# A factorization-machine tower: another order of pairs in the first chunk's layer 1

**Profile.** How to read it: one execution, slowest core, us unless ns; L and a number is a source line. 1 busy time by engine, 2 the same in 40 slices (tenths; PEclk the granted TensorE clock), 3 DMA queues, 4 the chain that set the end, 5 groups by cost and what they waited for, 6 DMA issues and landing times.

```text
span 955.7 us, 12000 instructions
## 1 busy us (share of the span) xinstructions
PE 926.0 (97%) x3166; PEld 596.2 (62%) x3166; DVE 894.2 (94%) x826; ACT 587.8 (62%) x708; POOL 747.9 (78%) x514
## 2 busy tenths in 40 slices
PE   2789999999999999999999999999999999999999
PEld 1356666666666666666666666666666666666665
DVE  1789999999999999999999999999999999999981
ACT  2466666666666566666666666666566666656654
POOL 6788889888888979888888888888988888865520
PEclk9999999999999999999999999999999999999999
DMA  6845544544554455345434544553454355444000
GB/s 197 328 149 195 174 138 175 189 153 149 195 193 135 157 189 186 129 181 194 162 141 181 189 154 148 194 191 131 164 189 177 133 186 194 160 145 173 1 0 1
DMA packets 44847, 153.37 MB, mean 160 GB/s; under 512 B 10040, under 2 KB 23096, under 8 KB 28569
## 3 DMA queue, kind: packets, MB, share of 16 engines
q1 hardware_dynamic: 34600, 147.97, 41.5%
q0 software_dynamic: 8192, 2.11, 2.6%
q10 hardware_dynamic: 2032, 3.02, 0.9%
HBM read 148.87 MB, written 4.20 MB: 160 GB/s over the span
## 4 chain that ended last, share of the span: by engine, by line
PE 94%; POOL 2%; DMA 1%; issue 1%; DVE 1%; ACT 1%; SPq 0%; ACTq 0%; DVEq 0%; POOLq 0%
PE banks L858 79%; PE banks L868 11%; POOL gathered L421 1%; PE banks L945 1%; PE banks L882 1%; PE banks L874 1%; DMA xsh<-x_scratch 1%; POOL plow L432 1%; PE banks L953 0%; PE banks L884 0%; DMA base_sb<-in_field_base 0%; DMA gathered<-in_tables,rows_now 0%; DVE whole L714 0%; DVE pfull L714 0%; DMA x_scratch<-gathered 0%
## 5 line engine op out<-in xcount | busy, mean ns | idle before, releaser
L432 POOL TENSOR_TENSOR plow<-pfull,phigh 128x1024 fp32r<-128x1024 f32 x192 | 456.4, 2393 | 101.9 <-ACT phigh L548 101.0
L421 POOL DMA_INDIRECT gathered<-in_tables,rows_now x256 | 246.0, 961 | 67.3 <-issue 57.1
L858 PE MATMUL banks<-whole,w_whole 128*128 128x512 f32 x640 | 295.3, 592 | 0.2 <-DVE whole L714 0.2
L548 ACT CAST phigh<-pfull 128x1024 fp32r<-128x1024 f32 x192 | 201.3, 1048 | 98.7 <-DVE pfull L714 97.1
L548 ACT CAST dhigh<-banks 128x1024 fp32r<-128x1024 f32 x160 | 162.2, 1014 | 143.0 <-DVE banks L714 142.0
L714 DVE TENSOR_TENSOR pfull<-xsh,banks 128x1024 f32<-128x1024 f32 x192 | 232.6, 1212 | 0.0
L714 DVE TENSOR_TENSOR banks<-xsh,banks 128x1024 f32<-128x1024 f32 x160 | 195.9, 1225 | 14.0 <-ACT banks L525 12.9
L858 PE MATMUL banks<-phigh,w_high 128*128 128x512 f32 x384 | 190.3, 496 | 6.7 <-POOL plow L432 6.7
L723 DVE TENSOR_TENSOR dlow<-banks,dhigh 128x1024 fp32r<-128x1024 f32 x160 | 194.9, 1218 | 1.1 <-ACT dhigh L548 1.1
L714 DVE TENSOR_TENSOR whole<-xsh,banks 128x1024 f32<-128x1024 f32 x160 | 194.0, 1213 | 0.6 <-ACT banks L525 0.6
L858 PEld LDWEIGHTS banks<-whole,w_whole 128*128 128x128 f32 x640 | 120.8, 189 | 104.8 <-issue 93.5
(11 more groups left out here) (60 smaller groups left out, 591.4 us busy)
## 6 DMA issues: line engine op xcount, KB each, us to landing
xsh<-x_scratch SPq DMA_DIRECT2D x127, 1024.0 KB, 6.3
xall<-x_scratch SPq DMA_DIRECT2D x31, 256.0 KB, 3.0
gathered<-in_tables,rows_now POOLq DMA_INDIRECT x256, 3.5
x_scratch<-gathered SPq DMA_DIRECT2D x126, 32.0 KB, 1.5
xsh<-x_scratch SPq DMA_DIRECT2D x2, 512.0 KB, 5.5
wt_sb<-in_wt SPq DMA_DIRECT2D x2, 512.0 KB
pfull<-in_w_split ACTq DMA_DIRECT2D x1, 768.0 KB, 4.8
pfull<-in_w_split ACTq DMA_DIRECT2D x1, 640.0 KB, 6.1
```

Of the source, the lines that this page charges most:

```text
L421: pool.indirect_dma_start(out=gathered[s][:, n * EMBED:(n + 1) * EMBED], out_offset=None, in_=tables, in_offset=bass.IndirectOffsetOnAxis( ...
L432: nc.gpsimd.tensor_tensor(plow[k][:, :, :], pfull[:, k, :, :], phigh[k][:, :, :], ALU.subtract).then_inc(low["P"], 1)
L548: nc.scalar.copy((phigh if kind == "P" else dhigh)[k][:, :, :], full).then_inc(high[kind], 1)
L858: last = nc.tensor.matmul(y, w, z, start=start and m == 0, stop=stop and m == len(terms) - 1)
```

**Timings so far.**

- median of three runs: 958.08 us (957.82 to 958.11)
- the profiled execution: 957.55 us
- its span: 955.7 us
- TensorE (PE) busy: 926.0 us, 97%
- VectorE (DVE) busy: 894.2 us, 94%
- GpSimd (POOL) busy: 747.9 us, 78%
- ScalarE (ACT) busy: 587.8 us, 62%

**Task.**

```python
e = jnp.stack([tbl_f[ids[:, f]] for f in range(32)], axis=1)     # 1024 x 32 x 16
x0 = h = e
for i in range(3):
    z = (x0[:, :, None, :] * h[:, None, :, :]).reshape(B, F * G, E)
    y = relu(einsum('oc,bce->boe', Ws[i], z) + bs[i][None, :, None])   # 128 maps
    x_keep, h = (y, y) if i == 2 else (y[:, :64, :], y[:, 64:, :])
    xs.append(x_keep)
z = jnp.sum(jnp.concatenate(xs, axis=1), axis=2)
h = jnp.concatenate([z, dense_ctx], axis=1)
h = jnp.maximum(h @ W_top1 + b_top1, 0.0)
h = jnp.maximum(h @ W_top2 + b_top2, 0.0)
y = h @ W_top3
```

**Patch.** All of it acts in chunk 0. The products of layer 1 are made in the order 0, 3, 2, 1, 4, 6, 7, 5 (before 2, 6, 0, 1, 3, 4, 5, 7) and contracted in the order 2, 0, 3, 6, 1, 4, 5, 7 (before 2, 6, 0, 1, 3, 4, 5, 7). ScalarE rounds pairs 0, 3, 1, 4, 7, 5. DVE takes the low part of pair 1 after six products (before four). GpSimd does the four gathers for two chunks ahead behind its four low parts (before one of them stood between the second and the third). Blocks of the first chunk are loaded in the order 1, 2, 3 (before 1, 3, 2).

```diff
-FIRST_MADE = [2, 6, 0, 1, 3, 4, 5, 7]
-FIRST_USE = [2, 6, 0, 1, 3, 4, 5, 7]
-FIRST_LOADS = [1, 3, 2]
+FIRST_MADE = [0, 3, 2, 1, 4, 6, 7, 5]
+FIRST_USE = [2, 0, 3, 6, 1, 4, 5, 7]
...
-                for b in FIRST_LOADS:
+                for b in range(1, BLOCKS):
                     load_tiles(0, 0, b * BLOCK, BLOCK, xsh_loaded[0][b])
...
+                early = 0 if starts_at_zero(c) else 1
                 take_low(1, c, s, 0)
                 take_low(1, c, s, 3)
-                gather_two(half, 1)
+                gather_two(half, early)
                 take_low(1, c, s, 4)
                 take_low(1, c, s, 7)
-                gather_two(half + 1, 3)
+                gather_two(half + early, half - early)
...
-                for g in (0, 1, 3, 4, 5):
+                for g in (0, 3, 1, 4) if first else (0, 1, 3, 4, 5):
                     take_high(1, c, s, g)
                 if not last:
                     copy_x(c + 1, b, next_turn)
                 take_high(1, c, s, 7)
+                if first:
+                    take_high(1, c, s, 5)
...
-                order = FIRST_MADE if first else MADE[1]
-                layer1(c, s, turn, order[0:4])
+                order, n = (FIRST_MADE, 6) if first else (MADE[1], 4)
+                layer1(c, s, turn, order[:n])
                 take_low(1, c, s, 1)
-                layer1(c, s, turn, order[4:8])
+                layer1(c, s, turn, order[n:])
                 take_low(1, c, s, 5)
```

More of the change, by code:

```diff
@@ L85 @@
            for order in (FIRST_MADE, FIRST_USE) for k in "WPD")
-assert FIRST_USE[0] == USE[1][0] and FIRST_USE[-1] == USE[1][-1] and FIRST_MADE[-1] == MADE[1][-1]
+assert FIRST_USE[0] == USE[1][0] and FIRST_USE[-1] == USE[1][-1]
 def shift(k, q):
```

**Forecast.** TensorE waits for GpSimd in the first chunk's layer 1; that layer ends 4.7 us earlier, but GpSimd's gathers leave 3.8 us at layer 2, which reaches the end: 958.1 - 3.8 = 954.3 us, range 953.1 to 956.3.

**After the run.** The kernel needs nearly the same time, 0.39% less.

The changed kernel took 953.81 us (median, 953.39 to 954.75), the kernel before, measured beside it, 957.59 us (957.14 to 958.11). The ratio is 0.9961 with a 95% interval of 0.995 to 0.9971: 3.8 us faster. Both medians are of six runs.

What follows compares the result with a forecast made beforehand.

Steps and rivals of the forecast that it cites:

- free from its gathers at 32.44: First chunk, before layer 1's low parts: GpSimd's gathers end at 32.44, then each low part needs 2.35 us.
- its low parts would end at 34.9, 37.3, 39.6 and 42.4: GpSimd in the first chunk's layer 1: four low parts end at these times, the last 4.8 us earlier than before.
- pair 7: First chunk's layer 1: sixth of the products, made near 39.0, rounded near 40.0, its low part ready at 42.4.
- the wait for a late rounding in the kernel before: GpSimd in layer 1 before the change: last two low parts come at 42.49 to 47.19, after late rounding and a gather.
- TensorE would begin layer 1 near 33.2 and end it at 46.1: First chunk's layer 1: pair 2 made at about 33.2, wait for pair 3 until 37.3, end about 46.1, 4.7 us earlier.
- its rival: Idle 31 to 33.2 drops TensorE's clock; 12 us of matmuls at half speed end near 55; 962 us; slower, chance 0.04.
- GpSimd's gathers would hold layer 2's low part until 52.7: First chunk: after 42.4 four gathers, the square's low part and three gathers; layer 2's first low part begins near 52.7.
- 3.8 us of the 4.7 stay: At layer 2: first low part ends near 55.1, where TensorE used to start at 58.87, so 3.8 us earlier.
- From 62 on TensorE has no gap: TensorE is busy all the time from 62 (12.00 of 12.00), so the 3.8 us shift reaches the end.
- The clock's fall of before: TensorE in the first chunk's layer 1 before the change: the clock falls to 0.57 in 45 to 49.

**Why the prediction was right, and where it missed.**

The main cause of the measured 3.8 us is GpSimd's list of work in the first chunk. From its first low part of layer 1 to the first one of layer 2 it holds four low parts of 2.35 us, seven gathers of 1.25 us (0.95 and 0.30 until the next) and the square's low part of 1.27 us, and TensorE cannot enter layer 2's second pair before GpSimd is through this list and has made that pair's low part. The new orders made GpSimd begin that list 2.27 us sooner (2.38 instead of 4.65 us after DVE's first product of layer 1) and took a wait of 2.22 us out of it, against 0.86 us of a new one. With the new orders alone, gathers where they had been, the kernel took 953.70 us against 957.99 us (ratio 0.9955, 0.9939 to 0.9972). With the gathers' new place alone it took 959.14 us (1.0014, 1.0004 to 1.0024). Which of the new orders (of products, roundings, contractions and block loads) gives how much was tried for the contractions alone.

- *GpSimd would be free from its gathers at 32.44, and its low parts would end at 34.9, 37.3, 39.6 and 42.4.* The times are right: the low parts began at 32.37 and 40.29 and ended near 34.7, 37.1, 39.4 and 42.67. What released the first one was another: the gathers were over at 31.42, and GpSimd waited 0.95 us for ScalarE's first rounding. That both came out near 32.4 is luck. Two slips changed no number: pair 7, the fourth P pair, is the seventh product and not the sixth (39.0 is the time of the seventh; it was made at 39.13), and the wait for a late rounding in the kernel before, 2.22 us, stood ahead of the second low part and not of the last two.
- *TensorE would begin layer 1 near 33.2 and end it at 46.1, 4.7 us earlier, the clock at full.* This step missed. It began at 33.62 and ended at 47.16, 3.6 us earlier. TensorE, idle from 31.1 to 33.6, ran at 0.50 of its clock from 34.5 to 37.6. The prediction had that fall only as its rival, and as lasting through the layer (12 us of matmuls, 962 us); it lasted 3.1 us and cost about 1 us: with three more matmuls, whose results nothing uses, in that idle stretch the clock held and layer 1 ended 0.9 us sooner after the first product. The rival's own sum does not come out either: 12 us at half speed from 33.2 on end at 57.2 and not near 55.
- *GpSimd's gathers would hold layer 2's low part until 52.7, so that 3.8 us of the 4.7 stay.* It began at 52.84. The number is right, the last hold was another by a hair: the gathers were through at 52.59, and ScalarE's rounding, which comes behind the end of layer 1, at 52.76. Two chains end within 0.2 us of each other there. That is why the missed clock did not show in the time: what it cost lay in slack that GpSimd's list had left anyway. With the clock held only 0.19 us of the 0.9 came through. The runs of the changed kernel fit: the one with a mean clock of 1.000 took 953.42 us, the five with 0.998 took 953.39 to 954.75 us.
- *From 62 on TensorE has no gap, so the shift reaches the end.* From the entry into layer 2's second pair to the end the span has 896.83 us before and 896.94 after. Right.
- *What the prediction did not name* is that the order of contractions is part of it. With both whole pairs (kind W) contracted first, as before, and all else as after, the kernel took 955.95 us against 957.41 us (0.9983, 0.9973 to 0.9993). The fourth pair of kind P, whose low parts GpSimd makes, is rounded into the buffer of the first, and TensorE must have used that one; ScalarE waited for it until 40.54 and GpSimd came to layer 2 1.06 us later. The alternation pays as an early return of a buffer. In the same profile the clock fell behind the entry into layer 2's second pair, and from there on it took 898.13 us instead of 896.94; how the loss in the median divides between the two is not shown.

The clock's fall of before was no source of the gain: with its waits in layer 1 filled by unused matmuls the kernel before kept its clock there and took 957.62 us against 957.41 us (1.0003, 0.9994 to 1.0013), since GpSimd's list held it all the same. Nor is the gain a matter of how many runs had a fall: among runs taken side by side with a mean clock of 1.000, the new orders alone took 953.55 and 952.37 us, and the kernel before 957.16 and 956.75 us.

A gather costs GpSimd its own time, 0.94 to 0.99 us in the rows between layer 1's low parts and layer 2's, though the data come by DMA. The Trainium skill, page "DMA: Bandwidth & Descriptors", section "SWDGE vs HWDGE vs iDMA", says that for DMAs issued from GpSimd a core of it works out the descriptors in software. The rows agree as far as they go: seven such gathers stand in GpSimd's list one behind the other and take its time, but what GpSimd does in it they do not show.

**What to carry to other kernels.**

Follow each engine's own list across a phase, and not only the engine that is busy most: work moved within the list of the engine that holds the phase gave nothing here (1.0014), and an earlier start and a removed wait did. Work moved into a wait of that list takes no time of its own: with the new orders alone a gather filled the wait of 0.86 us, and GpSimd came to layer 2's low part 1.17 us sooner after the first product than in the changed kernel, though the times (953.70 and 953.81 us) do not show it. Ask of a new order of use which buffer it gives back, and to whom. And an end of a phase that comes earlier than its successor can start is turned into idle time of TensorE, after which its clock may fall where no gap is left to hide it.

**What the runs showed of the hardware that was not expected.**

- Where the clock falls decides what it costs. In the first chunk's layer 1, with waits behind it, keeping the clock up brought TensorE into layer 2's second pair only 0.19 us (kernel after) and 0.52 us (kernel before) sooner. In TensorE's gapless stretch a fall cost 1.0 to 1.8 us, as far as single profiles tell: from that entry to the end of the span it took 898.29, 898.21 and 898.13 us in the three profiles in which the clock fell between 56 and 63, and 896.5 to 897.1 us in the five others.
- It fell behind idle stretches of 1.9, 2.0, 2.4, 2.5 and 3.6 us, and did not fall behind others of 2.3 and 2.5 us (the kernel before with filled waits, and the orders alone), nor at once behind the first of three in the kernel before, 2.0 us. The same kernel has both in different runs: with six instead of three unused matmuls ahead of layer 1 it took 955.15 to 955.44 us at a mean clock of 0.998, and 952.94 to 953.82 us at 1.000. In windows of half a microsecond the clock is 1.00 or 0.50, and between them only in the window that holds the switch (0.59). The Trainium skill, page "TensorE: Matmul & The Clock Gate", section "Part 1: The HAM clock gate", lists two states of this clock, 1.2 and 2.4 GHz; the windows agree.
- GpSimd's four gathers ahead of layer 1 ended 1.4 to 1.5 us after DVE's first product of the layer in three profiles, 2.7 us in four and 3.9 us in one, with the same list ahead of them. In the first three the first gather took 0.99 us, in the four 2.3 to 2.6 us. The DMA engines were near full at that time in all eight (a share of 0.97 to 1.05 from 25 to 28 us), so their load does not tell the cases apart. What differs is where the first gather falls beside DVE's low part of the layers' weights (w_low, a subtraction of 1.75 us and one of 1.49, shown as one row). Before the change:

```profile
25.98 3.15 DVE L813 TENSOR_TENSOR w_low<-pfull,w_high 128x1536 fp32r<-128x1536 f32 x2
26.02 2.58 POOL L421 DMA_INDIRECT gathered<-in_tables,rows_now  x1 [0.81 <-POOLq L418]
```

After it:

```profile
26.02 0.99 POOL L420 DMA_INDIRECT gathered<-in_tables,rows_now  x1 [0.81 <-POOLq L417]
...
26.20 3.15 DVE L815 TENSOR_TENSOR w_low<-pfull,w_high 128x1536 fp32r<-128x1536 f32 x2
```

In the four slow cases the gather began 0.04 to 0.31 us behind the first subtraction and ended 0.86 to 0.87 us behind its end. In the eighth profile a copy on GpSimd began 0.05 us behind it and took 1.75 instead of 0.20 us. In the three fast cases the gather began 0.12 and 0.18 us ahead of it, or 0.04 behind, and in this last one the subtraction took 1.82 us instead of 1.75. It looks as if whichever of the two begins first makes the other wait; no run here changed that by itself, so the cause stays open.
